# Relu on each channel's Gelu in the convolution stage instead of on the output stage's loads, and smaller last output spans

**Profiler page.** How to read it: one execution, slowest core, us unless ns; L and a number is a source line. 1 busy time by engine, 2 the same in 40 slices (tenths; PEclk the granted TensorE clock), 3 DMA queues, 4 the chain that set the end, 5 groups by cost and what they waited for, 6 DMA issues and landing times. The chain is left out here.

```text
span 1133.4 us, 25900 instructions; the slowest of 8 cores (1118.8 to 1133.4 us)
## 1 busy us (share of the span) xinstructions
PE 971.3 (86%) x7464; PEld 865.6 (76%) x7464; DVE 651.4 (57%) x864; ACT 598.2 (53%) x912; POOL 432.0 (38%) x891
## 2 busy tenths in 40 slices
PE   4586599999389899999999697999999995887787
PEld 4586599898279899999999697999999995222222
DVE  3376677666134677787777244787777773222222
ACT  3265466565233566666666233666666663433333
POOL 0000000000345667776776455677667672000000
PEclk9699699999689899999999798999999998989889
DMA  9996399999975799999999774999999995999997
GB/s 233 266 266 170 95 348 343 330 334 341 242 202 182 185 255 266 278 265 262 275 269 265 199 219 134 254 265 271 262 263 264 263 271 156 301 318 314 303 300 249
DMA packets 128727, 291.30 MB, mean 257 GB/s; under 512 B 24324, under 2 KB 49503, under 8 KB 128576
## 3 DMA queue, kind: packets, MB, share of 16 engines
q1 hardware_dynamic: 121424, 264.68, 82.5%
q10 hardware_dynamic: 7168, 24.97, 7.4%
HBM read 196.58 MB, written 93.00 MB: 255 GB/s over the span
## 5 line engine op out<-in xcount | busy, mean ns | idle before, releaser
L561 PE MATMUL psC<-y_high,mat_high 128*128 128x256 f32 x1152 | 338.7, 294 | 17.4 <-POOL d_top L708 12.3
L561 PE MATMUL psC<-y_low,mat_high 128*128 128x256 f32 x1152 | 322.4, 280 | 0.0
L561 PE MATMUL psC<-y_high,mat_low 128*128 128x256 f32 x1152 | 322.1, 280 | 0.0
L645 DVE TENSOR_TENSOR y_low<-d,y_high 128x1024 fp32r<-128x1024 f32 x192 | 236.7, 1234 | 77.4 <-ACT y_high L605 65.6
L561 PEld LDWEIGHTS psC<-y_high,mat_high 128*128 128x128 f32 x1152 | 219.1, 190 | 20.8 <-issue 19.9
L561 PEld LDWEIGHTS psC<-y_high,mat_low 128*128 128x128 f32 x1152 | 220.1, 191 | 0.0
L561 PEld LDWEIGHTS psC<-y_low,mat_high 128*128 128x128 f32 x1152 | 218.4, 190 | 0.0
L605 ACT CAST y_high<-d 128x1024 fp32r<-128x1024 f32 x192 | 200.4, 1044 | 2.0 <-DMA d<-y_d 0.8
L766 PE MATMUL psD<-g,w_out 96*96 96x512 f32 x268 | 136.6, 663 | 43.4 <-ACT g L747 41.6
L619 ACT ACTIVATE shared<-psC 128x272 f32<-128x272 f32 x192 | 76.4, 398 | 175.4 <-DMA g_d<-shared 133.0
L766 PEld LDWEIGHTS psD<-g,w_out 96*96 96x96 f32 x268 | 45.7, 179 | 133.5 <-issue 133.4
(11 more groups left out here) (91 smaller groups left out, 1635.3 us busy)
## 6 DMA issues: line engine op xcount, KB each, us to landing
d<-y_d SPq DMA_DIRECT2D x384, 271.8 KB, 5.2
y_d<-y SPq DMA_DIRECT2D x64, 544.0 KB, 5.5
g<-g_d SPq DMA_DIRECT2D x33, 768.0 KB, 19.9
g_d<-shared SPq DMA_DIRECT2D x192, 104.0 KB
y_d<-y SPq DMA_DIRECT2D x64, 272.0 KB, 5.1
xp<-in_x_patches SPq DMA_DIRECT2D x17, 768.0 KB, 14.3
xr<-in_x_tiles SPq DMA_DIRECT2D x33, 384.0 KB, 16.6
out<-xr ACTq DMA_DIRECT2D x33, 384.0 KB, 7.6
```

The lines of the kernel that those rows point to most:

```text
L561: pe.matmul(out[:, j * NT:(j + NJ - 1) * NT], mat[mk][:, t // 2 % 2, start:start + 128], parts[yk][:, q % 2 * (NJ - 1) * NT:(q % 2 + 1) * ...
L645: v.tensor_tensor(split(y_low, t % L_RING), own_patches(t), split(y_high, t % H_RING).bitcast(F32), ALU.subtract).then_inc(low_set, 1)
```

**Old kernel.**

| quantity | value |
|---|---|
| median of 3 runs | 1140.12 us (1137.36 to 1141.33) |
| profiled execution | 1134.94 us |
| span of its slowest core, of all cores | 1133.4 us, 1118.8 to 1133.4 us |
| busy PE, DVE, ACT, POOL | 86%, 57%, 53%, 38% of the span |
| L619, Gelu, 128x272, x192 | 76.4 us busy, 398 ns each; idle before 175.4 us, DMA g_d<-shared 133.0 |
| L747, Relu, 96x2048, x34 | 64.1 us busy, 1885 ns each; idle before 101.3 us, DMA g<-g_d 94.0 |
| L766, output matmuls, 96x512, x268 | 136.6 us busy; idle before 43.4 us, ACT g L747 41.6 |

**Task.**

```python
v = _gn(x)                                       # 32 groups of 3 channels
v = einsum('oc,bchw->bohw', w_in, v)             # 96 -> 384 channels
v = irfft2(rfft2(patches_8x8(v)) * fft_filt)     # a filter on each 8x8 patch
x12 = _dwconv(v, w_dw)                           # 3x3, one filter per channel
x1, x2 = x12[:, :HID], x12[:, HID:]
x1_3 = relu(_dwconv(x1, w_dw3))                  # 3x3
x2_5 = relu(_dwconv(x2, w_dw5))                  # 5x5
g = gelu(x1_3, approximate=False) * x2_5
out = x + einsum('oc,bchw->bohw', w_out, g)      # 192 -> 96 channels
```

**Patch.** In the convolution stage ACT runs a Relu in place over each channel's Gelu, once the Gelu has finished (a semaphore wait of ACT on itself), and the same over the 32x192 part of the top rows, once in four channels. The gate now waits for the Relu, and so does PE's next use of the PSUM bank. In the output stage there is no Relu: PE waits for the load itself, and ACT only issues stores. The spans are 32 of 1024 columns, then 512, 512, 256 and 256.

```diff
+        curved, top_curved = sem("curved"), sem("top_curved")
...
                 wait(act, g_out[t % G_RING], 32 * (t // G_RING))
-                act.activation(gt[:, t % G_RING], ps[:, OUT[0] + t % O_RING, 0:TILES], AF.Gelu).then_inc(gelu_set, 1)
+                act.activation(gt[:, t % G_RING], ps[:, OUT[0] + t % O_RING, 0:TILES], AF.Gelu).then_inc(curved, 1)
+                act.wait_ge(curved, t + 1)
+                act.activation(gt[:, t % G_RING], gt[:, t % G_RING], AF.Relu).then_inc(gelu_set, 1)
                 if t % TOPS == TOPS - 1:
                     act.wait_ge(top_done, t + 1)
                     wait(act, top_out, 16 * (t // TOPS - 1))
-                    act.activation(gt_top[:, t // TOPS % 2], top_part(t, 0), AF.Gelu).then_inc(top_gelu, 1)
+                    act.activation(gt_top[:, t // TOPS % 2], top_part(t, 0), AF.Gelu).then_inc(top_curved, 1)
+                    act.wait_ge(top_curved, t // TOPS + 1)
+                    act.activation(gt_top[:, t // TOPS % 2], gt_top[:, t // TOPS % 2], AF.Relu).then_inc(top_gelu, 1)
...
     STEP = 1024
     RING, P_RING = 6, 4
-    spans = [(at, min(STEP, GROW - at)) for at in range(0, GROW, STEP)]
+    TAIL = (512, 512, 256, 256)
+    spans = [(at, STEP) for at in range(0, GROW - sum(TAIL), STEP)]
+    spans += [(GROW - sum(TAIL[k:]), size) for k, size in enumerate(TAIL)]
...
         @block.scalar
         def _(act):
-            def rectify(n):
-                act.wait_ge(g_in[n % RING], 16 * (n // RING + 1))
-                part = g[:, n % RING, :, 0:spans[n][1]]
-                act.activation(part, part, AF.Relu).then_inc(rectified, 1)
-
-            rectify(0)
             for n, (at, size) in enumerate(spans):
-                if n + 1 < len(spans):
-                    rectify(n + 1)
                 act.wait_ge(added, n + 1)
                 act.dma_start(io["out"][:, at:at + size], xr[:, n % RING, 0:size]).then_inc(out_st[n % RING], 16)
...
             for n, (at, size) in enumerate(spans):
-                pe.wait_ge(rectified, n + 1)
+                pe.wait_ge(g_in[n % RING], 16 * (n // RING + 1))
                 wait(pe, added, n - P_RING + 1)
                 for c in range(0, size, 512):
                     for kt in range(2):
-                        ins = pe.matmul(ps[0:DIM, n % P_RING, c:c + 512], w_out[:, kt], g[:, n % RING, kt, c:c + 512], start=(kt == 0), stop=(kt == 1))
+                        ins = pe.matmul(ps[0:DIM, n % P_RING, c:min(c + 512, size)], w_out[:, kt], g[:, n % RING, kt, c:min(c + 512, size)], start=(kt == 0), stop=(kt == 1))
                 ins.then_inc(summed, 1)
```

More of the change, by code:

```diff
@@ L726, in stage_out @@
         x_in = [sem(f"xd_in{k}") for k in range(RING)]
-        rectified, summed, added = sem("rectified"), sem("summed"), sem("added")
+        summed, added = sem("summed"), sem("added")
         out_st = [sem(f"out_st{k}") for k in range(RING)]
```

**Estimate beforehand.** PE was taken to set the pace in the convolution stage, full DMA engines to bound the output stage. 2 us lost less 7 us won gave -5 us, 1135 us, range 1125 to 1150.

**Effect.** The kernel now needs 0.8% more time.

The changed kernel took 1146.56 us (median of 7 runs, 1142.95 to 1151.75) where the kernel before took 1137.36 us (7 runs, 1135.10 to 1141.33): a ratio of 1.008, 95% interval 1.0061 to 1.010. It is slower by about 9 us.

A forecast was written before the change was run, and what follows sets the result against it.

The forecast's parts named there:

- 2 us lost in the convolution stage: Convolution stage: likeliest loss 2 us, from a count of 0 to 4 us.
- 7 us won in the output stage: Output stage without its Relu: 1 us in the middle, 1 us at its start, 5 us at its end.
- ACT comes to 2.4 us of 2.7, still under PE: Convolution stage, per channel: ACT's 1.8 us plus 0.6 us for the Relus stays under PE's 2.7 us.
- 0 to 4 us of jitter and restarts: Convolution stage: loss from jitter and the restarts after each 96 channels, 0 to 4 us, likeliest 2.
- The 1.4 us by which SP, which issues the stores, lagged behind the gate: Landing loop: gate ended at 756.10, store issued at 757.52 behind loads; this slack takes up the gate's 0.5 us delay.
- the 0.5 us by which the gate comes later: Convolution stage, loop of Gelu, gate, store, landing: the added Relu and ACT's wait make the gate 0.5 us later.
- The strongest way to a slower kernel that was named: Landing loop without slack: 0.17 us per channel, 32 us for 192; half gives 1149 us. Slower by over 0.3%: 0.23.
- The Relu's price: Convolution stage, ACT: a Relu of the Gelu's shape costs at most 0.40 us, plus about 0.1 us for the wait.
- The 2 us for its start and middle: Output stage: 1 us from the start's table load and first Relu going, 1 us from the middle's Relus.
- The end, put at 5 us: Output stage's end: 1.92 us Relu goes, most of 5.38 us of matmuls overlaps loads, last add and store shorten: 5 us.

**Why the prediction was wrong: a late matrix once in four channels.**

In the convolution stage a channel is one of 192 passes, t = 0 to 191. PE multiplies by matrices in two parts; the second, `mat_low`, is made for two channels at a time by DVE, from what ACT has copied. A stall is the time from the start of PE's last matmul of one channel to that of its first of the next, over the 0.17 us that it takes when nothing holds PE, summed over 172 of the channels and averaged over the cores. A store has landed when its DMA is done; only then may the Gelu three channels on overwrite its slot of `gt`.

The prediction was 1135 us, 5 us under the 1140 us of before, as the sum of 2 us lost in the convolution stage and 7 us won in the output stage. Measured were 1146.6 us, 9 us more than before (ratio 1.008).

- **The step that failed is "ACT comes to 2.4 us of 2.7, still under PE", from which only 0 to 4 us of jitter and restarts were put down for the convolution stage.** Its channels took 14.8 us more. The share itself was about right: ACT was busy 84 us of 100. But an average over channels says nothing of the one channel in four in which ACT has the top rows too. There Gelu, Relu, top Gelu and top Relu run one after the other, and the copy to `y_high`, DVE's `y_low` and DVE's `mat_low`, which PE needs for the third channel after, come behind them.
- **The main cause.** The two Relus with their waits made that chain, from PE's side matmul (the one that releases the Gelu) to the first matmul of the third channel after, 1.04 us longer: 5.69 us in place of 4.65, where PE allows 5.48 us. The 0.83 us to spare became 0.21 us too much. Stalls of PE before the channels with t mod 4 = 2 rose from 6.0 to 19.5 us a core, all for `mat_low`. With the top rows' work moved one channel later, all Relus kept, they fell to 3.2 us and the time to a ratio of 1.0016 (0.9988 to 1.0043) to the kernel before, though 7.5 us of other stalls came up one channel later.
- **About half of it is the chain by itself, and half are landings that used to be absorbed.** Late landings delayed the Gelus at the head of this chain even more before, by 26.2 us a core in sum, against 11.3 us now (2.1 and 1.6 us with a fourth slot of `gt`), but PE had to wait before only 109 of 336 of these channels; now it does before all 336. With a fourth slot of `gt`, which takes the landing waits away, the changed kernel's stalls fell from 21.0 to 10.1 us a core and its time to a ratio of 0.9992 (0.997 to 1.0015) to the kernel before; 9.0 us of what stays are 0.21 us in the mean (median 0.16) at the 42 channels of this kind that were counted, close to what the sum of the chain leaves.
- **The loss does not go with the number of Relus.** With the 48 top Relus alone the stalls before these channels were 12.5 us, with the 192 others alone 11.0 us, with both 19.5 us and with none of them 7.3 us (each time with the output stage as changed).
- **The 1.4 us by which SP, which issues the stores, lagged behind the gate were to take up the 0.5 us by which the gate comes later; they did so in part.** The 1.4 us were one channel's; the mean lag was 0.5 to 1.0 us by t mod 4. It shrank by 0.15 to 0.39 us, for instance from 0.99 to 0.60 us at t mod 4 = 1. The loop over the landing did not come to set the pace: ACT's waits for landings fell from 133.0 to 37.3 us on the slowest cores. The strongest way to a slower kernel that was named, a landing loop that costs up to 0.17 us in every channel, 1149 us in all, comes near the measured time but not by its mechanism: before the other three channels in four the stalls fell from 2.7 to 1.5 us in sum.
- **The Relu's price, put at no more than 0.40 us, with 0.1 us for the wait, was nearly right**: 0.43 us and 0.09 us (from the end of the Gelu at 728.27 us to the start of the Relu at 728.36 us). It needed no new table load: ACT loads its table once for this stage in either kernel, before the first channel. The Trainium skill, "ScalarE: Activation LUTs", section "Table sets: the hidden batching unit", says that relu is in every set; by that rule the Relu adds no load, and the trace agrees.
- **The output stage won 4.0 us in the traces, and 6 us (3 to 9) in a run of its change alone, where 7 us were predicted.** The 2 us for its start and middle did not come. The first addition ended 3.0 us earlier and the 32nd 1.9 us, but the loads set the pace, and the last load of `g` landed 171.6 us after the stage's beginning in place of 171.4. The end, put at 5 us, gave 4.2: from that landing to the end of the span it took 4.6 us in place of 8.7. As predicted, most matmuls of the last 1536 columns ran while later columns were loading: PE's work after the last landing fell from 4.9 us, Relu included, to 1.9 us. On five of the eight cores each of the last four groups of matmuls began 0.2 to 0.7 us after its own load had landed. On the slowest core PE was 1.2 to 1.9 us behind the loads, after it had done 1024 of the 2048 columns before them at half clock.

The last rows of the slowest core of the changed kernel (windows: PE, PEld, DVE, ACT, POOL busy, PE clock, DMA share, GB/s; and the chain):

```profile
1131.20:1138.40 7.20, 7.16 (x9) 2.54 (x10) 0.00 (x1) 0.00 (x0) 0.00 (x0) 0.53 1.04 303
1138.40:1147.00 8.60, 8.42 (x24) 3.59 (x22) 4.24 (x6) 0.00 (x0) 0.00 (x0) 1.00 0.84 236
```

```profile
1107.91 23.09 DMA g<-g_d
...
1131.24 15.59 PE psD L765 x32
```

**What to carry to other kernels.**

When an engine off the path gets more work, do not stop at comparing its average share with that of the pace-setting engine; find the step of the pattern where it has the most work in a row, follow that run to what the pace-setting engine needs from it, and compare the sum with the time that is there. Slack in such a chain also absorbs the lateness of DMA landings, so spending it costs more than the part of the work that does not fit. Check at the start times, not at the idle times, whether PE waits.

**What the runs showed of the hardware beyond what was expected.**

- A stall of PE of 0.2 us leaves no idle time in the profile: in the changed kernel the top matmul at 732.78 is shown as 0.39 us long, and the next one starts at 733.16, where it started 0.17 us after the former in the kernel before (723.59 to 723.76). The Trainium skill, "Perfetto Trace Analysis", section "Tensor Engine Instruction (MATMUL, LD_WEIGHTS)", says that the end of a matmul in the profile is an estimate from its size; the rows agree.
- In the last 18 us of the slowest core of the changed kernel PE's granted clock was 0.53 for 7.2 us, nearly all at its level of 1.2 GHz; in the 11 us before that it had been 1.00 with PE busy 8.26 us, and in the 8.6 us after it was 1.00 again, PE having been busy 7.16 of the 7.20 us between. The 1024 columns of the first stretch took 7.2 us, against 3.66 us at full clock.
- A fourth slot of `gt` makes the kernel before 0.5% faster (ratio 0.9947, 0.9912 to 0.9983), though ACT, the engine that waits for the landings, is busy only 53% of the span.
